# Second cross attention: scores in two halves, heads summed in PSUM

## The diff under test

1. The scores of a tile are made in two halves (groups 0 and 1, then 2 and 3), and the semaphore counts halves. The first half of the tile after next is issued at the end of a turn of TensorE's loop, once groups 0 and 1 of the tile before have had their exponentials. VectorE's maxima of groups 0 and 1 are taken one turn earlier.
2. The values lie in blocks padded with zeros, 8 columns of a head and zeros elsewhere in its 32 columns. The products of the four heads of a group accumulate in PSUM, so that the sum is the output with heads in place: 32 products of 64 columns in place of 8 of 256 columns for a tile.
3. The output needs no mask: its eviction is a copy of 128 columns instead of a masked product of 512, and the projection one product instead of four. `omask` goes.
4. GpSimd sets the padded blocks to zero once, in the phase ahead (`x1_zero`).

```diff
@@ -121,7 +121,6 @@
         wv1 = sb("wv1", [CD, P])
         wo1 = sb("wo1", [P, P])
         gmask = sb("gmask", [P, 4])
-        omask = sb("omask", [P, 4])
         onesb = sb("onesb", [P, S], BF16)
         kTx = at(12288, (B * KEYS,))
         msk8 = pool[:, 16384:16384 + B * KEYS // 4].bitcast(U8)
@@ -129,9 +128,9 @@
         km = [at(512 * n, (4, KEYS)) for n in range(4)]
         prob1 = [at(2048 + 2048 * n, (H, KEYS)) for n in range(2)]
         PT1 = [at(6144 + 2048 * n, (4, 4, P)) for n in range(2)]
-        Om = [at(10240 + 512 * n, (4, 2, S)) for n in range(2)]
+        Om = [at(10240 + 512 * n, (P,)) for n in range(2)]
         qs = [at(11264 + 128 * n, (P,)) for n in range(2)]
-        vs = [at(11520 + 256 * n, (2, P)) for n in range(2)]
+        vs = [at(19456 + 1280 * n, (8, 160)) for n in range(2)]
         nmx1 = sb("nmx1", [P, H])
         sm1 = sb("sm1", [P, 2, H])
         rs1 = sb("rs1", [P, 2, H])
@@ -425,7 +424,7 @@
             def masked_keys(t):
 
                 if t >= 2:
-                    g.wait_ge(S_("x1_sc"), t - 1)
+                    g.wait_ge(S_("x1_sc"), 2 * (t - 1))
                 for u in range(2):
                     b = 2 * t + u
                     g.tensor_tensor(km[2 * (t % 2) + u],
@@ -487,6 +486,8 @@
                 g.tensor_tensor(xc, xc, xn[:, c % 2], ALU.add).then_inc(S_("x_own"), 1)
             g.wait_ge(ld["msk"], 16)
             g.tensor_scalar(mrow, msk8, -1.0, BIG, ALU.add, ALU.mult).then_inc(S_("x1_mask"), 1)
+            for n in range(2):
+                g.memset(vs[n], 0.0).then_inc(S_("x1_zero"), 1)
             end_phase(g, 1)
             g.wait_ge(S_("x1_gmask"), 2)
             masked_keys(0)
@@ -676,20 +677,22 @@
                                            wv1[:], start=True, stop=True)
                         mm.then_inc(S_("x1_v"), 1)
 
-                def scores(t):
+                def scores(t, half):
 
                     if t >= T:
                         return
-                    pe.wait_ge(S_("x1_km"), 2 * t + 2)
-                    pe.wait_ge(S_("x1_qev"), t + 1)
-                    wait(pe, S_("x1_exp"), 4 * t)
-                    for g in range(4):
+                    groups = (2 * half, 2 * half + 1)
+                    if half == 0:
+                        pe.wait_ge(S_("x1_km"), 2 * t + 2)
+                        pe.wait_ge(S_("x1_qev"), t + 1)
+                    wait(pe, S_("x1_exp"), 4 * t - 2 + 2 * half)
+                    for g in groups:
                         for u in range(2):
                             off = KEYS * (2 * t + u)
                             pe.matmul(ps(g)[64 * u:64 * u + 64, :], onesb[32 * g:32 * g + 1, :],
                                       mrow[32 * g:32 * g + 1, off:off + KEYS][:, None, :].broadcast_to([1, 4, KEYS]),
                                       start=True, stop=False)
-                    for g in range(4):
+                    for g in groups:
                         for u in range(2):
                             r = slice(32 * g, 32 * g + 32)
                             mm = pe.matmul(ps(g)[64 * u:64 * u + 64, :], qs[t % 2][r, 64 * u:64 * u + 64],
@@ -718,10 +721,11 @@
                     pe.wait_ge(S_("x1_vev"), t + 1)
                     wait(pe, S_("x1_om"), t)
                     for u in range(2):
-                        for g in range(4):
-                            mm = pe.matmul(ps(5)[32 * g:32 * g + 32, 4 * S * u:4 * S * u + 4 * S],
-                                           vs[t % 2][:, u, 32 * g:32 * g + 32],
-                                           PT1[t % 2][:, g, :, 64 * u:64 * u + 64], start=True, stop=True)
+                        for m in range(4):
+                            for g in range(4):
+                                mm = pe.matmul(ps(5)[32 * g:32 * g + 32, S * u:S * u + S],
+                                               vs[t % 2][:, 4 * u + g, 32 * m:32 * m + 32],
+                                               PT1[t % 2][:, g, m, S * u:S * u + S], start=(m == 0), stop=(m == 3))
                     mm.then_inc(S_("x1_o"), 1)
 
                 def project(t):
@@ -731,19 +735,18 @@
                     pe.wait_ge(S_("x1_om"), t + 1)
                     pe.wait_ge(S_("x1_qev"), min(t + 4, T))
                     pe.wait_ge(S_("x1_vev"), min(t + 3, T))
-                    for m in range(4):
-                        mm = pe.matmul(ps(7)[:, 0:P], Om[t % 2][:, m].rearrange("p u s -> p (u s)"), wo1[:],
-                                       start=(m == 0), stop=(m == 3))
-                    mm.then_inc(S_("x1_y"), 1)
+                    pe.matmul(ps(7)[:, 0:P], Om[t % 2], wo1[:], start=True, stop=True).then_inc(S_("x1_y"), 1)
 
                 queries(0)
                 queries(1)
                 pe.wait_ge(S_("x1_qev"), 2)
                 project_values(0)
                 pe.wait_ge(S_("x1_mask"), 1)
-                scores(0)
+                scores(0, 0)
+                scores(0, 1)
+                scores(1, 0)
                 for t in range(T + 1):
-                    scores(t + 1)
+                    scores(t + 1, 1)
                     turns1(t, 0)
                     turns1(t, 1)
                     wait(pe, S_("x1_add"), t - 1)
@@ -753,6 +756,7 @@
                     values(t - 1)
                     turns1(t, 2)
                     turns1(t, 3)
+                    scores(t + 2, 0)
                     project(t - 1)
 
             xattn0()
@@ -1148,8 +1152,6 @@
                 dve.tensor_reduce(gmask[:], hmask[:].rearrange("p (g m) -> p m g", m=4), AX.X, ALU.add).then_inc(S_("x1_gmask"), 1)
                 dve.wait_ge(S_("x1_gmask"), 1)
                 dve.tensor_scalar(gmask[:], gmask[:], XA_SCALE[1], None, ALU.mult).then_inc(S_("x1_gmask"), 1)
-                dve.wait_ge(S_("x1_gmask"), 2)
-                dve.tensor_scalar(omask[:], gmask[:], 1.0 / XA_SCALE[1], None, ALU.mult).then_inc(S_("x1_gmask"), 1)
 
             def xattn1():
 
@@ -1158,7 +1160,7 @@
                     if t >= T:
                         return
                     dve.wait_ge(S_("x1_q"), t + 1)
-                    wait(dve, S_("x1_sc"), t - 1)
+                    wait(dve, S_("x1_sc"), 2 * (t - 1))
                     dve.tensor_copy(qs[t % 2], ps(7)[:, P:2 * P]).then_inc(S_("x1_qev"), 1)
 
                 def copy_values(t):
@@ -1167,13 +1169,16 @@
                         return
                     dve.wait_ge(S_("x1_v"), t + 1)
                     wait(dve, S_("x1_o"), t - 1)
-                    dve.tensor_copy(vs[t % 2], ps(7)[:, 2 * P:4 * P].rearrange("p (u d) -> p u d", d=P)).then_inc(S_("x1_vev"), 1)
+                    if t == 0:
+                        dve.wait_ge(S_("x1_zero"), 2)
+                    dve.tensor_copy(vs[t % 2].rearrange("p a (m d) -> p a m d", d=40)[:, :, :, 0:8],
+                                    ps(7)[:, 2 * P:4 * P].rearrange("p (a m d) -> p a m d", m=4, d=8)).then_inc(S_("x1_vev"), 1)
 
                 def maximum(t, g):
 
                     if t >= T:
                         return
-                    dve.wait_ge(S_("x1_sc"), t + 1)
+                    dve.wait_ge(S_("x1_sc"), 2 * t + g // 2 + 1)
                     dve.tensor_reduce(nmx1[:, 4 * g:4 * g + 4], ps(g).rearrange("p (m k) -> p m k", k=KEYS), AX.X,
                                       ALU.max, negate=True).then_inc(S_("x1_mx"), 1)
 
@@ -1191,9 +1196,7 @@
                         return
                     dve.wait_ge(S_("x1_o"), t + 1)
                     wait(dve, S_("x1_y"), t - 1)
-                    dve.tensor_tensor(Om[t % 2].rearrange("p m u s -> p u m s"),
-                                      ps(5).rearrange("p (u m s) -> p u m s", u=2, s=S),
-                                      omask[:, None, :, None].broadcast_to([P, 2, 4, S]), ALU.mult).then_inc(S_("x1_om"), 1)
+                    dve.tensor_copy(Om[t % 2], ps(5)[:, 0:P]).then_inc(S_("x1_om"), 1)
 
                 def reciprocals(t, half):
 
@@ -1217,20 +1220,22 @@
                 copy_query(0)
                 copy_query(1)
                 copy_values(0)
+                maximum(0, 0)
+                maximum(0, 1)
                 for t in range(-1, T + 1):
-                    maximum(t + 1, 0)
-                    maximum(t + 1, 1)
+                    maximum(t + 1, 2)
                     copy_turned(t, 0)
-                    maximum(t + 1, 2)
+                    maximum(t + 1, 3)
                     copy_turned(t, 1)
-                    maximum(t + 1, 3)
                     if t >= 0:
                         copy_values(t + 1)
                         copy_query(t + 2)
                     outputs(t - 1)
                     reciprocals(t + 1, 0)
+                    maximum(t + 2, 0)
+                    maximum(t + 2, 1)
+                    reciprocals(t + 1, 1)
                     add(t - 1)
-                    reciprocals(t + 1, 1)
 
             for c in range(CH):
                 dve.wait_ge(ld[f"x{c}"], 16)
```

## What the kernel has to compute

```python
x = x + L0_xattn(layernorm(x), ctx, ...)
x = x + L0_attn(layernorm(x), ...)         # a state-space scan
x = x + L0_ffn(layernorm(x), ...)          # a mixture of experts
x = x + L1_xattn(layernorm(x), ctx, mask, Wq, Wk, Wv, Wo)
x = x + L1_attn(layernorm(x), W)
x = x + L1_ffn(layernorm(x), ...)

# L1_xattn, h = 16 heads of d = 8
q, k, v = x @ Wq, ctx @ Wk, ctx @ Wv       # split into heads
sim  = einsum('bhid,bhjd->bhij', q, k) / sqrt(8), masked keys to a large negative number
attn = softmax(sim over j)
out  = einsum('bhij,bhjd->bhid', attn, v)  # heads side by side again
return out @ Wo
```

## Where the time went without the edit

| | |
|---|---|
| median of 3 runs | 874.71 us (872.66 to 877.0) |
| profiled execution | 870.99 us, span 869.3 us |
| TensorE matmuls (PE) busy | 741.3 us, 85% of the span |
| VectorE (DVE) busy | 510.6 us, 59% |
| ScalarE (ACT) busy | 413.7 us, 48% |
| GpSimd (POOL) busy | 315.3 us, 36% |
| chain that ended last, by engine | PE 64%, ACT 14%, DVE 13%, issue 5% |
| chain, largest line | ACT L1503 (the exponentials of the second cross attention) 9% |
| mean granted TensorE clock | 0.925 of full speed |

### Its profile

How to read it: one execution, slowest core, us unless ns; L and a number is a source line. 1 busy time by engine, 2 the same in 40 slices (tenths; PEclk the granted TensorE clock), 3 DMA queues, 4 the chain that set the end, 5 groups by cost and what they waited for, 6 DMA issues and landing times.

```text
span 869.3 us, 15711 instructions
## 1 busy us (share of the span) xinstructions
PE 741.3 (85%) x5887; PEld 471.5 (54%) x5887; DVE 510.6 (59%) x939; ACT 413.7 (48%) x1424; POOL 315.3 (36%) x239
## 2 busy tenths in 40 slices
PE   3799999999875798986975888887769699999997
PEld 3688888888751233334452655554353245464647
DVE  3557657657456899996363666766483442332424
ACT  0336446446436688762103878775335142423321
POOL 0264533233222899883413676673210000000000
PEclk9989999999997799997995899999689799999999
DMA  8911110110000000001000000000003633324201
GB/s 205 247 57 48 47 47 7 44 49 11 3 1 0 1 0 0 2 0 49 0 1 1 1 2 1 2 2 2 9 1 59 129 72 66 79 55 89 52 1 49
DMA packets 23942, 32.37 MB, mean 37 GB/s; under 512 B 3434, under 2 KB 18266, under 8 KB 23642
## 3 DMA queue, kind: packets, MB, share of 16 engines
q1 hardware_dynamic: 23866, 31.36, 15.7%
HBM read 29.91 MB, written 1.44 MB: 36 GB/s over the span
## 4 chain that ended last, share of the span: by engine, by line
PE 64%; ACT 14%; DVE 13%; issue 5%; DMA 2%; POOL 1%; SPq 0%; DVEq 0%; ACTq 0%
ACT pool L1503 9%; PE bank L955 8%; PE bank L971 7%; PE bank L621 5%; PE bank L589 5%; PE bank L634 5%; PE bank L571 5%; DVE pool L1290 4%; PE bank L978 4%; PE bank L605 3%; PE bank L695 2%; ACT bank L1560 2%; PE bank L531 2%; PE bank L865 2%; PE bank L874 2%
## 5 line engine op out<-in xcount | busy, mean ns | idle before, releaser
L1648 ACT ACTIVATE pool<-bank,b 128x512 f32<-128x512 f32 x96 | 66.0, 687 | 119.7 <-PE bank L955 119.7
L422 POOL TENSOR_TENSOR pool<-pool,rs 128x1024 f32<-128x1024 f32 x32 | 60.6, 1896 | 133.7 <-DVE rs L1102 133.7
L1503 ACT ACTIVATE pool<-bank,nmx 128x128 f32<-128x128 f32 x256 | 89.6, 402 | 31.5 <-DVE nmx L1177 31.5
L1474 ACT ACTIVATE pool<-bank,nmx 128x128 f32<-128x128 f32 x256 | 89.8, 423 | 6.6 <-DVE nmx L1084 6.6
L469 POOL TENSOR_TENSOR pool<-pool 128x512 f32<-128x512 f32 x64 | 79.2, 1269 | 16.9 <-DVE pool L1281 16.9
L955 PE MATMUL bank<-xnT,w 128*128 128x512 f32 x192 | 84.9, 592 | 0.0
L439 POOL TENSOR_TENSOR pool<-pool,rs 128x1024 f32<-128x1024 f32 x32 | 60.3, 1896 | 51.4 <-DVE rs L1205 51.4
L1290 DVE TENSOR_TENSOR_SCAN pool<-bank,pool 128x512 f32<-128x512 f32 x64 | 76.2, 1210 | 1.4 <-POOL pool L469 1.4
L514 POOL MEMSET pool<- 128x2048 f32 x1 | 1.8, 1804 | 194.5 <-PE bank L971 194.5
L1474 ACT ACTIVATION_READ_ACCUMULATOR pool<-bank,nmx 128x1 f32 x256 | 67.4, 263 | 0.0
L1484 ACT COPY pool<-bank 128x512 f32<-128x512 f32 x32 | 17.2, 589 | 102.7 <-PE bank L605 102.7
(11 more groups left out here) (198 smaller groups left out, 1477.5 us busy)
## 6 DMA issues: line engine op xcount, KB each, us to landing
pool<-in_ctxT SPq DMA_DIRECT2D x32, 192.0 KB, 4.4
pool<-leaf_rows SPq DMA_DIRECT2D x12, 512.0 KB, 9.3
bselb<-leaf_rows SPq DMA_DIRECT2D x12, 512.0 KB, 10.6
cx<-in_ctx SPq DMA_DIRECT2D x8, 192.0 KB, 2.7
ctxT<-in_ctxT SPq DMA_DIRECT2D x1, 1536.0 KB, 23.5
x_sb<-in_x SPq DMA_DIRECT2D x4, 256.0 KB, 4.0
w<-in_q_w SPq DMA_DIRECT2D x2, 512.0 KB, 7.9
w<-in_k_w SPq DMA_DIRECT2D x2, 512.0 KB, 5.4
```

The source lines that it names most:

```text
L1474: ex = act.activation(prob[t % 2][:, h, :], ps(g)[:, P * j:P * j + P], ACT.Exp, bias=nmx[:, h:h + 1], accum_out=sm[:, t % 2, h:h + 1])
L1503: ex = act.activation(prob1[t % 2][:, h, :], ps(g)[:, P * m:P * m + P], ACT.Exp, bias=nmx1[:, h:h + 1], accum_out=sm1[:, t % 2, h:h + 1])
L1648: act.activation(hT[g2 % 2][:, k, :], ps(n % 4), ACT.Relu, bias=b1[:, w, k:k + 1]).then_inc(S_("lf_h"), 1)
```

## Timing with the edit

Run time went down by 2.6%.

The changed kernel takes 853.45 us (848.06 to 855.23, 4 runs) where the kernel before takes 874.25 us (872.66 to 877.0, 4 runs): 20.8 us less by the medians, a ratio of 0.9744 with a 95% interval of 0.9701 to 0.9788. It is faster. Ratios in this document are taken over the runs within 1.5% of the fastest of the same kernel, which leaves out one run of the kernel with values and projection alone, and a ratio need not be the quotient of the two medians given. The forecast was 860 us, with 850 to 870 as its range.

A forecast was written before the change was run, and what follows sets the result against it. A turn between exponentials and next scores bounds the second cross attention at 8.19 us a tile; with halves TensorE bounds it at about 7.2, 1.0 less over fifteen tiles: 874.7 - 15 = 860 us, 8 times in 10 between 850 and 870.

The forecast's parts named there:

- The turn of two engines: Second cross attention: no engine full; exponentials, then next scores and first maximum (2.1 us), set the period of 8.19 us a tile.
- Who sets the end: Second cross attention after the change: TensorE, close before ScalarE (floor 6.63 us), sets about 7.2 us a tile with some waiting.
- TensorE's work: TensorE per tile of the second cross attention: 6.74 + 1.2 - 0.87 = 7.1 us after the change.
- The base: TensorE's work a tile before the change: 6.74 us, from 16.46 us busy in 20 us, which is 2.44 tiles.
- The value products: TensorE, second cross attention: 16 records at 1.07 us a tile become 64 at some 2.3 us, 1.2 more.
- The halves: Second cross attention scores: next tile's first half made during second half's exponentials, ScalarE no longer standing still; no TensorE cost added.
- The projection: TensorE's output projection in the second cross attention: 1.16 us a tile falls to a quarter, 0.87 less.
- The rival way to slower: Value records cost 67 ns each: 64 take 4.3 us, TensorE 9.1 us a tile, 888 us; chance of slower 0.07.
- The zeroing: GpSimd's zeroing lies in an earlier phase than the second cross attention and was expected to be hidden there; no size given.

## Looking back

### Why the prediction was right in its direction, and where its steps missed

The forecast was 15 us less, from 8.19 to 7.2 us a tile over fifteen tiles; 20.8 us less and 6.77 us a tile were measured. The 1.42 us that a tile lost make 21.3 us over fifteen tiles.

**The main cause** of the gain is that the scores are made in halves: the first half of the next tile's scores is written while ScalarE is still busy with the second half of this tile's exponentials, so that ScalarE no longer stands still in every tile until all score products and the first maximum are done. Before, it waited for the maxima 12.5 us in eight tiles, between 500 and 565 us; now, in that stretch, the profile shows no wait of it for them. Its waits before (us in total, times, longest):

```profile
ACT pool L1503 <- DVE nmx L1177: 12.5, 8, 2.2
```

With the scores in halves and nothing else changed the kernel took 0.9881 (0.9841 to 0.9922) of the time before; with the padded values and the single projection alone, the scores made at once, 1.0067 (1.0028 to 1.0107), so these by themselves gain nothing; both together took 0.9744. The second half of the change matters only once the first is there: with the halves alone TensorE was busy 20.00 of 20 us and a tile took 7.21 us, and the single projection, 0.47 instead of 1.16 us, makes the room for 6.77 us; that it is the projection is read from the groups of the profile, as no run changed it by itself. The length of the second cross attention in the profiled executions tells the same: 144.4 us before, 129.6 with the halves alone, 148.2 with values and projection alone, 122.3 with both.

**The turn of two engines, right.** The forecast said that no engine was full and that the period was a turn between exponentials and scores. Undisturbed tiles took 7.96 us before and take 6.77 us now, and ScalarE's waits for the maxima are gone from the steady tiles.

**Who sets the end, missed.** "TensorE, close before ScalarE" was the forecast. ScalarE is busy 6.67 and TensorE 6.63 of 6.77 us, so both are close, but the chain of waits is a loop over three engines that closes in 6.77 us: the first half of a tile's scores, VectorE's two maxima of it, the reciprocals for the second half of the tile before, GpSimd's division by them, its masked keys, and the next first half. The forecast had no term for it. The loop comes from the order that the change gave VectorE, in which those reciprocals stand behind the two maxima: in one tile the last exponential that they need was done at 521.22 us, VectorE stood idle until 521.66 us for the scores, and the reciprocals began at 522.87 us, with GpSimd idle 0.94 us for them. No run puts the reciprocals first; with ScalarE busy 6.67 us a tile, an estimate is that this could win at most 0.1 us of the 6.77. With the projection moved ahead of the first half of the scores another loop, over TensorE and VectorE, closed in 6.81 us, and the ratio was 0.9791 (0.9757 to 0.9825), the same within the noise.

**TensorE's work, 7.1 us forecast, 6.63 measured: four terms were off and partly cancel.** Two tiles of the kernel before, one at full clock and one not (windows of TensorE: length, busy, clock, DMA, GB/s):

```profile
542.06:550.02 7.96, 6.35 (x70) 1.00 0.00 0
550.02:558.83 8.81, 7.79 (x71) 0.81 0.01 4
```

- The base was mis-sized. The forecast started from 6.74 us a tile, a mean over a stretch with a granted clock of 0.91. In tiles at full clock, such as 542.06 to 550.02 us, the kernel before has 6.35 us of TensorE work. In the changed kernel the granted clock stands at 1.00 in every tile read from 493 to 540 us.
- The value products were priced at 1.2 us more, from 36 ns a record in another part's products of 64 columns (a float32 product shows as two records). Measured: 64 records in 1.10 us, 17 ns each, against 1.07 us for the 16 wide ones: 0.03 more. The Trainium skill, page "TensorEngine Tiling (Array Packing)", section "Instruction Overhead", gives about 60 cycles of overhead for each product on this chip; taken for each record, 64 times 60 cycles at 2.4 GHz would be 1.6 us, an estimate from that page. The measured 1.10 us is less, and the measurement decides.
- The halves were taken to cost nothing. They cost 1.03 us by the chains of waits: 2.40 us for two parted halves against 1.37 us for all scores at once. By TensorE's busy time a tile they cost 0.86 us (7.21 against 6.35, nothing else changed) to 0.92 us (6.63 against 5.71, the rest changed too). A half has eight records that use two of the four groups of 32 rows; they take 1.03 us, and with all four groups in use sixteen records take 1.07 us. That the records run side by side is seen in their durations, about 587 ns each, of which sixteen fit into 1.07 us. The Trainium skill says, on the page "TensorEngine Tiling (Array Packing)" in the section "Key Properties", that different tiles of the array can load weights and multiply in parallel; the trace agrees, by those 1.07 us.
- The projection was to fall by 0.87 us; it fell by 0.69, from 1.16 to 0.47.

Together: 6.35 + 0.03 + 1.03 - 0.69 = 6.72 us, beside 6.63 measured; with 0.92 for the halves it is 6.61. The two largest misses, 1.2 us too many for the values and about 1 us too few for the halves, nearly cancel, which is luck: either of them alone would have moved the forecast of the tile by about 1 us; the mean clock in the base, 0.39 us, is most of what is left between 7.1 and 6.7.

**The rival way to slower** was that every small value record costs what a wide one does, 67 ns, which would have made 888 us. At 17 ns a record it did not occur.

**The zeroing** on GpSimd takes 2.27 us in the phase ahead, and GpSimd then idles 25.56 us: hidden, as forecast.

### What to carry to other kernels

Where no engine is full and a tile's period is one engine's work plus the latency of the engines that feed it, split the feeding step so that half of it runs under the other's work; making other work shorter does nothing until then, and may even cost something by the clock. Before splitting, look at what the whole step had running side by side on TensorE: a half that leaves half of the row groups empty can take as long as the whole. Then price what is left on every engine at full clock, for the next limit is close: here two engines ended within 0.1 us of each other. And read what the split delays: a step taken earlier in an engine's fixed order holds up what stands behind it, here the reciprocals behind the maxima.

### What the runs showed of the hardware

- Sixty-four product records of 64 columns, in four groups of 32 output partitions, took 1.10 us, 17 ns each, against 67 ns for records of 256 columns: a quarter of the columns cost about a quarter of the time, with hardly a price for the number of instructions.
- TensorE's granted clock turned a saving into a loss. With 5.71 us of work in 7.96 us the mean clock of the next tile was 0.65 (a mean over a stretch at 1.2 GHz, which is 0.5, and one at 2.4 GHz) and it took 9.04 us, in turn with tiles of 7.96 us; the kernel took 1.0067 (1.0028 to 1.0107) of the time before. The kernel before, with 6.35 us of work in 7.96, had a tile of 8.81 us at 0.81 between tiles at 1.00. With the changed kernel's 6.63 of 6.77 us the clock stayed at 1.00.
